# Null keys merged for two heads by one product, and the product of the null values moved into the first iteration

## Chip, cores and metric

One core of a Trainium2 chip runs the whole program. The metric is the device time of one execution in microseconds (us); the time of a kernel is the median of its runs.

## What is computed

One decoder layer on x of 16 sequences x 256 tokens x 128 features, in float32: self-attention with 16 heads of 64, cross-attention to a short context, and a feed-forward that is linear, each followed by a layer norm. The change touches the self-attention alone. Cut to what matters:

```python
q = (xn @ w_q)                      # xn: layer norm of x, times gamma; 16 heads x 64
k, v = split(xn @ w_kv)
nk, nv = null_kv[:, :, 0], null_kv[:, :, 1]       # 2 null keys and values per head
k, v = concat([nk, k]), concat([nv, v])
q, k = l2norm(q) * q_scale, l2norm(k) * k_scale
sim  = q @ k.T * 8 + alibi, causal                # 256 x 258 per head
out  = (softmax(sim) @ v) @ w_out
```

The null keys and null values don't depend on the sequence. So the kernel folds them into weights once: `wn` (128 x 32) is w_q times the normed null keys, so that xn @ wn gives the raw scores of all 32 null keys (16 heads x 2); `null_v` (32 x 128) is the null values times w_out, so that the null probabilities times `null_v` give their share of the output.

## The kernel before

Five instruction streams (TensorE PE, VectorE DVE, ScalarE ACT, GpSimd POOL and the DMA queue of SyncE) are written out by hand, each in program order, and wait for each other by semaphores. A prologue prepares the weights and the first two sequences; then a loop of 16 iterations, one a sequence, runs the stages of several sequences interleaved (scores of sequence i, projections of i+1 and i+2, cross-attention of i-1, feed-forward of i-2); a short tail finishes the last ones.

PSUM has eight banks. `take(bank, read_by, value)` on PE waits until the engine that last read the bank has done so, and notes who will read it next: whoever writes into bank T0 after the null values waits for `nullv_copied`.

The part that the change touches is in the prologue, in PE's order: transposes and projections of sequence 0, `turn_null_keys` (one transpose of the normed null keys; ACT copies the result into `nkT`, 128 rows = 64 features twice, 32 columns), transposes of sequence 1 and its projections 0 to 3, `merged_nulls`, `null_values`, `project_nulls(0)`, then projections 4 to 7 of sequence 1, the values of sequence 0, and the transposes `turn_qk` of sequence 0. Iteration 0 begins behind that.

- `merged_nulls` (L454) multiplies w_q by the null keys, head by head: 16 products, each with 64 rows of weights (even heads in the upper half of the array into bank T0, odd heads in the lower half into T1) and 2 columns. A float32 product stands as two matmuls in the trace, so these are 32 records.
- `split_wn` on DVE (L940) splits the result into a rounded part and the rest: two casts and two subtractions, one per bank. `wn_split` releases PE.
- `null_values` (L464) is 8 accumulating products, 16 records of 128 columns, into bank T0. PE issues it only when `wn_split` has been given, since it takes T0. `copy_null_v` on DVE (L961) reads it.
- `project_nulls(0)` (L510) needs `wn`; ACT copies its result (`copy_nullraw`, L1322), and only then may PE write bank J0 again, which the next projection does.

SP's queue holds all loads of the prologue; those of the null values go into a part of the tile `pr[0]` that the first iteration's scores overwrite.

In iteration 0 PE's order is: scores of the first query tile with `project_v(1, 0..1)` between, `scores(0, 1, 0)`, `project_v(1, 2)`, `scores(0, 1, 1)`, `project_v(1, 3)`, `turn_probs(0, 0)` (transposes into bank T0), `scores(0, 1, 2)`, `turn_probs(0, 1)`, and so on. DVE takes the minimum of each chunk of scores (`mask_scores`, L1030); behind chunk 3 it copies `turn_probs(0, 0)` out of T0 (`copy_pT`, L1056).

Of the kernel before, what the change touches and what calls it, by code (L numbers as in the profile page):

```python
# [32 lines left out]
F32 = mybir.dt.float32  # L33
F32R = mybir.dt.float32r
ALU = mybir.AluOpType
ACT = mybir.ActivationFunctionType
# [77 lines left out]
def program(nc, x, ctxT, gamma, w_q, w_kv, wqT, wvT, wout, nk, nvT, q_scale, k_scale,  # L114
            xwq, xwk, xwv, xbq, xbk, xbv, xwoT, xbo, w1b, w2T, b2, ident_in, dist_in, nullbias_in,
            hmask_in, hmask2_in, out):
    with ExitStack() as ctx:  # L117
# [3 lines left out]
        def sem(name):  # L121
            return ctx.enter_context(nc.semaphore(name))
# [98 lines left out]
        wqk_raw = pr[1][:, 0:8, :].rearrange("p h k -> p (h k)")  # L221
        wv_raw = pr[1][:, 8:12, :].rearrange("p h k -> p (h k)")
        wqT_s = pr[0][:, 0:8, :]
        nvT_s = pr[0][:, 8:10, :].rearrange("p h k -> p (h k)").rearrange("p (c n) -> p c n", c=HP)
        dist = x3[:].rearrange("p t d -> p (t d)")
        nkrow, nksc = (xp[1][0:NN, 2 * k:2 * k + 2, :].rearrange("p h k -> p (h k)") for k in range(2))
        nksq = xp[1][0:NN, 4, :]
# [46 lines left out]
        alibi_ready_dve = sem("alibi_ready_dve")  # L274
        kscale_ready = sem("kscale_ready")
        nkssq_ready = sem("nkssq_ready")
        nkrow_ready = sem("nkrow_ready")
        wsplit_ready = sem("wsplit_ready")
        wn_split = sem("wn_split")
# [151 lines left out]
        def _(pe):  # L431
# [16 lines left out]
            def turn_null_keys():  # L448

                pe.wait_ge(nkrow_ready, 1)  # L450
                take('T0', nkT_copied, 1)
                pe.transpose(psT[0][:, 0:NN], nkrow, ident[0:NN, 0:NN]).then_inc(nkT_ready, 1)

            def merged_nulls():  # L454
                pe.wait_ge(h_loaded, 16 * 2)
                take('T0', wn_split, 1)
                take('T1', wn_split, 1)
                for h in list(range(0, H, 2)) + list(range(1, H, 2)):
                    r = slice(DH * (h % 2), DH * (h % 2) + DH)
                    mm = pe.matmul(psT[h % 2][:, NULLS * (h // 2):NULLS * (h // 2 + 1)], wqT_s[r, h // 2, :],  # L460
                                   nkT[r, NULLS * h:NULLS * (h + 1)], start=True, stop=True)
                mm.then_inc(wn_ready, 1)

            def null_values():  # L464
# [252 lines left out]
            for c in range(4):  # L717
                project_qk(1, c)
            merged_nulls()
            null_values()  # L720
            project_nulls(0)
            for c in range(4, QK_CHUNKS):
                project_qk(1, c)
# [9 lines left out]
            def iteration(i, w, g):  # L733


                d, f, a, c, e, p = stages(i)

                scores(i, 0, 0)
                if c:
                    x1_turn(i - 1)  # L740
                if a:
                    project_v(i + 1, 0)
                scores(i, 0, 1)
                if c:
                    cross_q(i - 1)
                if a:
                    project_v(i + 1, 1)
                scores(i, 1, 0)
                if e:
                    x2_turn(i - 2)  # L750
                if a:
                    project_v(i + 1, 2)
                scores(i, 1, 1)
                if e:
                    feed_forward(i - 2, (i - 2) // 2)
                if a:
                    project_v(i + 1, 3)
                turn_probs(i, 0)
                scores(i, 1, 2)
                turn_probs(i, 1)  # L760
                turn_nulls(i, 0)
                weigh_values(i, 0)
                turn_probs(i, 2)
                scores(i, 1, 3)
                weigh_values(i, 1)
                turn_probs(i, 3)
                weigh_values(i, 2)
                weigh_values(i, 3)
                if c:
                    cross_scores(i - 1, 0)  # L770
                if i == 0:
                    context_kv()
                if f:
                    xn_turn(i + 2)
                join_heads(i, 0, 0)
                join_heads(i, 0, 1)
                weigh_nulls(i, 0)
                turn_probs(i, 4)
                turn_probs(i, 5)
                turn_nulls(i, 1)  # L780
                if c:
                    cross_scores(i - 1, 1)
                if f:
                    project_qk(i + 2, 0)
                for k in range(4, PC):
                    weigh_values(i, k)
                    if k + 2 < PC:
                        turn_probs(i, k + 2)
                    if w and k == 5:
                        merge_ffn(g)  # L790
                    if f and k == 4:
                        project_qk(i + 2, 1)
                    if a and k in (5, 7):
                        turn_qk(i + 1, k - 5)
                        turn_qk(i + 1, k - 4)
                    if f and k == 6:
                        project_qk(i + 2, 2)
                    if w and k == 7:
                        turn_ffn(g)
                    if f and k == 8:  # L800
                        project_qk(i + 2, 3)
                    if k == 9:
                        join_heads(i, 1, 0)
                        if f:
                            project_qk(i + 2, 4)
                if c:
                    turn_cross_probs(i - 1, 0)
                    turn_cross_probs(i - 1, 1)
                if f:
                    project_qk(i + 2, 5)  # L810
                join_heads(i, 1, 1)
                weigh_nulls(i, 1)
                if a:
                    turn_qk(i + 1, 4)
                    turn_qk(i + 1, 5)
                if c:
                    weigh_cross_values(i - 1, 0)
                    turn_cross_probs(i - 1, 2)
                    turn_cross_probs(i - 1, 3)
                if a:  # L820
                    turn_qk(i + 1, 6)
                    turn_qk(i + 1, 7)
                if f:
                    project_qk(i + 2, 6)
                if c:
                    weigh_cross_values(i - 1, 1)
                if f:
                    project_qk(i + 2, 7)
                if c:
                    merge_cross_heads(i - 1)  # L830
                if f:
                    project_nulls(i + 2)
# [22 lines left out]
        def _(dve):  # L855
# [55 lines left out]
            def split_wqk(c):  # L911
# [5 lines left out]
                dve.tensor_tensor(wqk_lo[:, col], wqk_raw[:, col], wqk_hi[:, col].bitcast(F32),  # L917
                                  ALU.subtract).then_inc(wsplit_ready, 1)

            def null_squares():  # L920
                dve.wait_ge(n_loaded, 16 * 3)
                steps.mark(dve.tensor_tensor(nksq, nkrow[:, 0:DH], nkrow[:, 0:DH], ALU.mult))
                steps.mark(dve.scalar_tensor_tensor(out=nksc[:, 0:DH], in0=nksc[:, 0:DH],
                                                    scalar=-ATTN_SCALE * SEED_SCALE, in1=nksc[:, DH:2 * DH],
                                                    op0=ALU.mult, op1=ALU.mult))
                steps.wait(dve)
                steps.mark(dve.tensor_reduce(nkst[:, 0:1], nksq, AX.X, ALU.add))
                steps.wait(dve)
                dve.tensor_scalar(nkst[:, 1:2], nkst[:, 0:1], 1e-24, None, ALU.max).then_inc(nkssq_ready, 1)
# [9 lines left out]

            def split_wn():  # L940
                dve.wait_ge(wn_ready, 1)
                hi, lo = (w[:].rearrange("p (c r n) -> p c r n", r=2, n=NULLS) for w in (wn_hi, wn_lo))
                ps = [psT[r][:, 0:NN // 2].rearrange("p (c n) -> p c n", n=NULLS) for r in range(2)]
                for r in range(2):
                    steps.mark(dve.tensor_copy(hi[:, :, r, :], ps[r]))
                steps.wait(dve)
                for r in range(2):
                    last = dve.tensor_tensor(lo[:, :, r, :], ps[r], hi[:, :, r, :].bitcast(F32), ALU.subtract)
                    if r == 0:
                        steps.mark(last)  # L950
                last.then_inc(wn_split, 1)

            def split_wv(c):
                dve.wait_ge(vo_loaded, 16 * 2)
# [175 lines left out]
            split_wqk(2)  # L1130
            split_wqk(3)
            ln1_begin(1)
            null_squares()
            norm_null_keys()
            ln1_end(1)
# [10 lines left out]
            floor_squares(1)  # L1146
            split_wn()
            norms(0, 1)
            copy_null_v()
            scale_rows()  # L1150
            dve.wait_ge(b_loaded, 16)
            null_scores(0)
# [14 lines left out]
            def iteration(i, w, g):  # L1167
# [13 lines left out]
                for k in range(8):  # L1181
                    mask_scores(i, 1, (k,))
                    if k == 1:
                        if p:
                            sum_squares(i + 1, 1, 1)
                            floor_squares(1)
                        denominators(i, 0)
                    if k == 3:
                        if e:
                            add_h2(i - 2)  # L1190
                        copy_pT(i, 0)
                    if k == 5:
                        copy_pT(i, 2)
# [70 lines left out]
        def _(act):  # L1264
# [23 lines left out]

            def copy_nkT():
                act.wait_ge(nkT_ready, 1)  # L1290
                act.activation(nkT[:], psT[0][:, 0:NN], ACT.Copy).then_inc(nkT_copied, 1)

            def context_kv():
                act.wait_ge(g_loaded, 16 * 14)
# [429 lines left out]
```

## Time and profile before

| | |
|---|---|
| median of 3 runs | 915.85 us (914.98 to 917.3) |
| the profiled execution | 922.4 us, span 920.6 us |
| mean granted clock of TensorE | 0.961 |
| PE busy | 804.6 us, 87% of the span |
| DVE busy | 716.6 us, 78% |
| ACT busy | 663.2 us, 72% |
| POOL busy | 424.2 us, 46% |

Times in rows are microseconds from the start of the span, durations too unless ns is written. A row of a timeline gives the start, the duration from the first to the end of the last of the merged instructions, engine, line of the kernel, operation, output <- inputs, shapes and how many; in brackets the idle time of the engine before it, and who ended it. PEclk is the granted clock of TensorE in a stretch: 1.00 is the upper of its two levels (2.4 GHz) and 0.50 the lower (1.2 GHz).

### The profile page before, as it was taken

Reading aid. Unit: us, or ns where it says so; the run is one execution under the profiler, and the core shown is the slowest. Engines: PE = TensorE matmul, PEld = TensorE weight load, DVE = VectorE, ACT = ScalarE, POOL = GpSimd, SP = SyncE. Lnnn points to the kernel's source line nnn. Section 1 sums busy time; section 2 is a strip of 40 time slices with the busy share of each in tenths; the row PEclk is TensorE's granted clock in tenths of the full one; section 3 lists DMA queues with packets and bytes.
Section 4 is the critical chain, followed back from the end, with each engine's and each line's share of the span. In section 5 each row is a group of like instructions: output and inputs, shape, how many; then the busy total and the mean of one; then the engine's idle time right before and its main releaser. Section 6 shows DMA issues by size and latency. Waiting matters only on the chain. (4 is left out here: it accounts for less than half of the span.)

```text
span 920.6 us, 19543 instructions
## 1 busy us (share of the span) xinstructions
PE 804.6 (87%) x6469; PEld 582.9 (63%) x6469; DVE 716.6 (78%) x2504; ACT 663.2 (72%) x1994; POOL 424.2 (46%) x356
## 2 busy tenths in 40 slices
PE   5879989898998989898998989898998989888953
PEld 3657657575666757576675757566675757566622
DVE  6574686988879797888969797888969787887644
ACT  4386777959687786968777786968778695857521
POOL 0317063463717365472727356371836447273511
PEclk9599999999999999999999999999999999999965
DMA  6000001000100001000100001000100000000000
GB/s 204 11 6 2 12 2 36 7 2 11 31 12 7 13 7 36 1 6 14 30 13 7 13 7 31 6 7 13 27 16 7 7 7 25 7 7 7 7 1 12
DMA packets 26418, 15.62 MB, mean 17 GB/s; under 512 B 4304, under 2 KB 25552, under 8 KB 26320
## 3 DMA queue, kind: packets, MB, share of 16 engines
q1 hardware_dynamic: 26320, 14.38, 5.5%
q8 instruction: 53, 0.87, 0.4%
q14 instruction: 45, 0.37, 0.1%
HBM read 12.27 MB, written 2.10 MB: 16 GB/s over the span
## 5 line engine op out<-in xcount | busy, mean ns | idle before, releaser
L1578 POOL TENSOR_TENSOR pr<-pr,rden 128x512 f32<-128x512 f32 x192 | 192.9, 1039 | 170.3 <-DVE rden L1045 170.3
L1350 ACT ACTIVATE pr<-pr,nmin 128x256 f32<-128x256 f32 (+1 forms) x512 | 225.4, 447 | 0.0
L1030 DVE CUSTOM_DVE_ANT_0 pr<-psS,alibi,nullmin 128x256 f32<-128x256 f32 (+1 forms) x512 | 180.3, 413 | 16.9 <-PE psS L555 16.8
L577 PE MATMUL psT<-ident,pr 128*128 128x128 f32 x768 | 123.4, 287 | 18.5 <-POOL pr L1578 18.5
L555 PE MATMUL psS<-kT,qT 64*128 64x256 f32 (+1 forms) x1024 | 111.2, 345 | 32.1 <-DVE nmin L1030 30.4
L1569 POOL TENSOR_TENSOR qk<-qk,rn 128x1024 f32<-128x1024 f32 x64 | 121.0, 1910 | 32.7 <-DVE rn L883 32.7
L577 PEld LDWEIGHTS psT<-ident,pr 128*128 128x128 f32 x768 | 81.5, 142 | 54.9 <-POOL pr L1578 26.7
L555 PEld LDWEIGHTS psS<-kT,qT 64*128 64x128 f32 x1024 | 78.6, 188 | 58.6 <-issue 56.6
L1308 ACT ACTIVATE qk<-psJ 128x512 f32<-128x512 f32 x128 | 75.4, 591 | 47.4 <-PE psJ L445 47.1
L1350 ACT ACTIVATION_READ_ACCUMULATOR pr<-pr,nmin 128x1 f32 x512 | 99.0, 193 | 0.0
L986 DVE TENSOR_REDUCE ssq<-sq 128x16 f32<-128x1024 f32 x64 | 77.6, 1213 | 26.3 <-ACT sq L1316 26.3
L1611 POOL TENSOR_TENSOR x1b<-x,bo 128x256 f32<-128x256 f32 x16 | 11.7, 732 | 167.0 <-DVE r L1102 154.3
L1380 ACT ACTIVATE xp<-xp 128x1024 f32<-128x1024 f32 x32 | 33.9, 1059 | 74.4 <-DVE xp L1090 74.4
L600 PE MATMUL psY<-pT,val 128*64 128x128 f32 x1024 | 78.6, 284 | 2.9 <-ACT aoT L1336 2.5
L1585 POOL TENSOR_TENSOR xp<-xp,xrden 128x1024 f32<-128x1024 f32 x32 | 60.9, 1904 | 43.8 <-DVE xrden L1097 43.7
L537 PE MATMUL psS<-ident,qk 128*128 128x128 f32 x512 | 70.1, 276 | 3.4 <-DVE qT L1020 2.5
L600 PEld LDWEIGHTS psY<-pT,val 128*64 128x64 f32 x1024 | 53.9, 136 | 29.6 <-issue 19.3
L1367 ACT ACTIVATE pT<-psT 128x512 f32<-128x512 f32 x112 | 65.5, 584 | 6.5 <-PE psT L577 6.5
L443 PE MATMUL psJ<-wqk_hi,xnT_hi 128*128 128x512 f32 x128 | 63.8, 499 | 5.3 <-DVE xnT_lo L980 3.0
L1316 ACT ACTIVATE sq<-qk 128x1024 f32<-128x1024 f32 x64 | 65.8, 1052 | 0.4
L537 PEld LDWEIGHTS psS<-ident,qk 128*128 128x128 f32 x512 | 56.7, 140 | 9.6 <-DVE qT L1020 3.6
L1270 ACT ACTIVATE ln_small<-ln_small 128x2 f32<-128x2 f32 x64 | 12.7, 199 | 69.3 <-DVE ln_small L875 69.3
(147 smaller groups left out, 1691.9 us busy)
## 6 DMA issues: line engine op xcount, KB each, us to landing
w1s<-w1b SPq DMA_DIRECT2D x8, 258.0 KB, 2.9
xres<-x SPq DMA_DIRECT2D x16, 128.0 KB, 2.1
w2s<-w2T SPq DMA_DIRECT2D x8, 256.0 KB, 3.2
out<-x SPq DMA_DIRECT2D x16, 128.0 KB, 1.8
xin<-x SPq DMA_DIRECT2D x15, 128.0 KB, 2.3
pr<-w_kv SPq DMA_DIRECT2D x2, 512.0 KB, 5.1
pr<-w_q SPq DMA_DIRECT2D x1, 512.0 KB, 3.6
wo<-wout SPq DMA_DIRECT2D x1, 512.0 KB, 7.7
```

The costliest lines, as they stand in the source:

```text
L537: mm = pe.transpose(psS[isk][:, P * j:P * (j + 1)], qk[n % 2][t][:, col:col + P], ident[:])
L555: mm = pe.matmul(psS[score_bank(t, c)][:, keys * j:keys * (j + 1)], qT[r, h // 2, P * t:P * (t + 1)], kT[r, h // 2, 0:keys], start=True, s ...
L577: mm = pe.transpose(psT[c % 2][:, P * j:P * (j + 1)], pr[t][:, h, P * kt:P * (kt + 1)], ident[:])
L600: mm = pe.matmul(bank[r, P * pair:P * (pair + 1)], val[b % 2][:, kt, DH * h:DH * (h + 1)], pT[c % 4][:, P * j:P * (j + 1)], start=(kt == 0 ...
L986: steps.mark(dve.tensor_reduce(ssq[:, t, H * half:H * (half + 1)], sq[:, HD * half:HD * (half + 1)].rearrange("p (h d) -> p h d", d=DH), A ...
L1030: dve.tensor_tensor_reduce(pr[t][:, h, :], psS[score_bank(t, c)][:, keys * j:keys * (j + 1)], alibi[:, h, SEQ - keys:SEQ], 1.0, nullmin[:, ...
L1308: act.activation(qk[n % 2][t][:, 512 * j:512 * (j + 1)], psJ[c % 2][:], ACT.Copy).then_inc(qk_copied_act, 1)
L1316: act.activation(sq[:, col], qk[n % 2][t][:, col], ACT.Square).then_inc(qk_squared, 1)
L1350: act.activation(pr[t][:, h, :], pr[t][:, h, :], ACT.Exp, bias=nmin[:, t, h:h + 1], scale=-1.0, accum_out=dparts[:, t, h, 0:1]).then_inc(e ...
L1367: act.activation(pT[c % 4][:], psT[c % 2][:], ACT.Copy).then_inc(pT_copied_act, 1)
L1569: pool.tensor_tensor(v, v, rn[:, t, H * k:H * (k + 1)].unsqueeze(2).broadcast_to([P, H, DH]), ALU.mult).then_inc(qk_normed, 1)
L1578: pool.tensor_tensor(pr[t][:, hs, :], pr[t][:, hs, :], rden[:, t, hs].unsqueeze(2).broadcast_to([P, heads, P * (t + 1)]), ALU.mult).then_i ...
```

## The change

- `merged_nulls` becomes 8 products, one for each pair of heads: 128 rows of weights (both heads), 4 columns, all into bank T0. For that `nkT` holds a block layout: in each pair's four columns the first two have the even head's key in rows 0 to 63 and zeros below, the last two the odd head's key in rows 64 to 127 and zeros above. DVE clears `nkT` early in the prologue (`clear_nkT`), and ACT copies two halves with a stride in place of the whole.
- `split_wn` becomes one cast and one subtraction of 32 columns.
- `null_values` moves from the prologue to iteration 0, between `project_v(1, 3)` and `turn_probs(0, 0)`; `copy_null_v` moves on DVE to the place behind chunk 3 of `mask_scores(0, 1)`, ahead of `copy_pT(0, 0)`. So that the loaded null values live long enough, their load goes into a part of `xp[1]`.

```diff
-        nvT_s = pr[0][:, 8:10, :]...
+        nvT_s = xp[1][:, 8:12, :]...
+        nkT_cleared = sem("nkT_cleared")
             def turn_null_keys():
-                take('T0', nkT_copied, 1)
+                take('T0', nkT_copied, 2)
             def merged_nulls():
                 take('T0', wn_split, 1)
-                take('T1', wn_split, 1)
-                for h in list(range(0, H, 2)) + list(range(1, H, 2)):
-                    r = slice(DH * (h % 2), DH * (h % 2) + DH)
-                    mm = pe.matmul(psT[h % 2][:, NULLS * (h // 2):NULLS * (h // 2 + 1)], wqT_s[r, h // 2, :],
-                                   nkT[r, NULLS * h:NULLS * (h + 1)], start=True, stop=True)
+                for c in range(HP):
+                    pair = slice(2 * NULLS * c, 2 * NULLS * (c + 1))
+                    mm = pe.matmul(psT[0][:, pair], wqT_s[:, c, :], nkT[:, pair], start=True, stop=True)
             merged_nulls()
-            null_values()
             project_nulls(0)
...
                     project_v(i + 1, 3)
+                if i == 0:
+                    null_values()
                 turn_probs(i, 0)
...
+            def clear_nkT():
+                dve.memset(nkT[:], 0.0).then_inc(nkT_cleared, 1)
             def split_wn():
-                (two casts, two subtractions: one of each per bank)
+                steps.mark(dve.tensor_copy(wn_hi[:], psT[0][:, 0:NN]))
+                steps.wait(dve)
+                dve.tensor_tensor(wn_lo[:], psT[0][:, 0:NN], wn_hi[:].bitcast(F32), ALU.subtract).then_inc(wn_split, 1)
             ln1_begin(1)
+            clear_nkT()
             null_squares()
             norms(0, 1)
-            copy_null_v()
             scale_rows()
                     if k == 3:
+                        if i == 0:
+                            copy_null_v()
                         copy_pT(i, 0)
             def copy_nkT():
-                act.activation(nkT[:], psT[0][:, 0:NN], ACT.Copy).then_inc(nkT_copied, 1)
+                act.wait_ge(nkT_cleared, 1)
+                for r in range(2):
+                    rows = slice(DH * r, DH * (r + 1))
+                    act.activation(nkT[rows, ...][:, :, r, :], psT[0][rows, ...][:, :, r, :],
+                                   ACT.Copy).then_inc(nkT_copied, 1)
```

## Rows read from the trace of the kernel before

**Rows 1.** Windows: busy us of each engine (instructions), granted clock, DMA share, GB/s
```profile
30.00:40.00 10.00, 9.27 (x48) 8.32 (x47) 3.33 (x12) 0.74 (x3) 3.76 (x2) 0.50 0.01 2
43.00:44.00 1.00, 1.00 (x4) 0.74 (x4) 0.00 (x0) 0.32 (x2) 0.00 (x0) 0.62 0.00 0
50.00:60.00 10.00, 7.99 (x70) 6.34 (x70) 7.76 (x43) 7.60 (x20) 0.00 (x0) 1.00 0.05 14
68.00:69.00 1.00, 1.00 (x6) 0.41 (x4) 0.16 (x1) 1.00 (x5) 1.00 (x2) 0.50 0.00 0
```

**Rows 2.** Timeline of PE in the prologue, 28 to 52 us
```profile
28.64 6.16 PE L460 MATMUL psT<-nkT,pr 64*128 64x2 f32 x32
35.52 3.59 PE L468 MATMUL psT<-wo,pr 128*32 128x128 f32 x16 [0.73 <-DVE wn_lo L948]
39.05 0.40 PE L443 MATMUL psJ<-wn_hi,xnT_hi 128*128 128x32 f32 x1
...
40.83 0.79 PE L443 MATMUL psJ<-wqk_hi,xnT_hi 128*128 128x512 f32 x1 [0.31 <-ACT nullraw L1325]
...
51.07 1.03 PE L537 MATMUL psS<-ident,qk 128*128 128x128 f32 x8
```

**Rows 3.** Timeline of DVE in the prologue, 31 to 40 us
```profile
31.57 0.18 DVE L992 TENSOR_SCALAR ssq<-ssq 128x32 f32<-128x32 f32 x1
34.83 0.26 DVE L945 CAST wn_hi<-psT 128x16 fp32r<-128x16 f32 x2 [3.08 <-PE psT L460]
35.12 0.26 DVE L948 TENSOR_TENSOR wn_lo<-psT,wn_hi 128x16 fp32r<-128x16 f32 x2
...
39.16 0.28 DVE L963 COPY null_v<-psT 32x128 f32<-32x128 f32 x1 [3.23 <-PE psT L468]
```

**Rows 4.** Groups by form, 28 to 42 us: busy us, mean ns of one | idle before
```profile
L460 PEld LDWEIGHTS psT<-nkT,pr 64*128 64x128 f32 x32 | 6.1, 327 | 0.7 <-issue 0.7
...
L444 PEld LDWEIGHTS psJ<-wn_lo,xnT_hi 128*128 128x128 f32 x2 | 0.7, 336 | 0.0
```

**Rows 5.** Timeline of ACT in the prologue
```profile
23.81 0.23 ACT L1270 ACTIVATE lnq<-ssq 128x32 f32<-128x32 f32 x1 [4.73 <-DVE ssq L992]
...
40.55 0.22 ACT L1325 ACTIVATE nullraw<-psJ 128x64 f32<-128x64 f32 x1 [8.27 <-PE psJ L445]
```

**Rows 6.** Timeline of DVE: early prologue, and four small clears later
```profile
15.84 0.15 DVE L879 TENSOR_TENSOR nkst<-nkst 32x1 f32<-32x1 f32 x1 [3.42 <-ACT nkst L1272]
...
54.78 0.53 DVE L1080 MEMSET xwide<- 64x32 f32 x4
```

**Rows 7.** Timeline of POOL in the prologue
```profile
36.01 3.76 POOL L1569 TENSOR_TENSOR qk<-qk,rn 128x1024 f32<-128x1024 f32 x2 [6.63 <-DVE rn L883]
```

**Rows 8.** Timeline of PE in iteration 0, 63 to 84 us
```profile
63.13 1.13 PE L555 MATMUL psS<-kT,qT 64*128 64x256 f32 x8 [1.22 <-DVE nmin L1030]
...
66.78 0.66 PE L577 MATMUL psT<-ident,pr 128*128 128x128 f32 x4 [1.62 <-POOL pr L1578]
67.36 1.84 PE L555 MATMUL psS<-kT,qT 64*128 64x256 f32 x8
...
81.97 1.95 PE L610 MATMUL psY<-wo,aoT 128*128 128x128 f32 x16
```

**Rows 9.** Timeline of DVE in iteration 0, 67 to 70 us
```profile
67.47 0.69 DVE L1056 COPY pT<-psT 128x512 f32<-128x512 f32 x1
69.34 0.48 DVE L1030 CUSTOM_DVE_ANT_0 pr<-psS,alibi,nullmin 128x256 f32<-128x256 f32 x1 [1.18 <-PE psS L555]
```

**Rows 10.** Timeline of PE: the first projections of the prologue
```profile
7.77 0.77 PE L443 MATMUL psJ<-wqk_hi,xnT_hi 128*128 128x512 f32 x1 [1.31 <-DVE xnT_lo L980]
...
12.60 0.60 PE L445 MATMUL psJ<-wqk_hi,xnT_lo 128*128 128x512 f32 x1
13.02 0.41 PE L443 MATMUL psJ<-wqk_hi,xnT_hi 128*128 128x512 f32 x1
13.27 0.40 PE L444 MATMUL psJ<-wqk_lo,xnT_hi 128*128 128x512 f32 x1
```

More of the change, by code:

```diff
@@ L223, in program @@
         wqT_s = pr[0][:, 0:8, :]
-        nvT_s = pr[0][:, 8:10, :].rearrange("p h k -> p (h k)").rearrange("p (c n) -> p c n", c=HP)
+        nvT_s = xp[1][:, 8:12, :].rearrange("p h k -> p (h k)").rearrange("p (c n) -> p c n", c=HP)
         dist = x3[:].rearrange("p t d -> p (t d)")
@@ L941, in split_wn @@
                 dve.wait_ge(wn_ready, 1)
[L942 to L945, printed above, removed]
+                steps.mark(dve.tensor_copy(wn_hi[:], psT[0][:, 0:NN]))
                 steps.wait(dve)
[L947 to L951, printed above, removed]
+                dve.tensor_tensor(wn_lo[:], psT[0][:, 0:NN], wn_hi[:].bitcast(F32), ALU.subtract).then_inc(wn_split, 1)
             def split_wv(c):
@@ L1290, in copy_nkT @@
                 act.wait_ge(nkT_ready, 1)
-                act.activation(nkT[:], psT[0][:, 0:NN], ACT.Copy).then_inc(nkT_copied, 1)
+                act.wait_ge(nkT_cleared, 1)
+                for r in range(2):
+                    rows = slice(DH * r, DH * (r + 1))
+                    act.activation(nkT[rows, :].rearrange("p (c r n) -> p c r n", r=2, n=NULLS)[:, :, r, :],
+                                   psT[0][rows, 0:NN].rearrange("p (c r n) -> p c r n", r=2, n=NULLS)[:, :, r, :],
+                                   ACT.Copy).then_inc(nkT_copied, 1)
             def context_kv():
```

## The prediction, as put on record before the changed kernel ran

> **What bounds the kernel now.** The page shows PE as the busiest engine, 87% of the span, but the change touches only some ten microseconds of the prologue and one place of the first iteration, so a share over the span says nothing here. I read the windows of the first 80 us, then the timelines of PE, DVE and ACT there side by side, then the waits. The windows show where the prologue is slow: from 30 to 40 us PE is busy 9.27 of 10 us, while DVE does 3.33 and ACT 0.74, and TensorE's granted clock is 0.50, its lower level [rows 1]. The timelines show why the others do so little: DVE is done with the squares at 31.75 and then sits 3.08 us until PE's merged products end; it sits 3.23 us more until the null values end [rows 3]; ACT sits 8.27 us until `project_nulls(0)` is there [rows 5]. PE runs through `merged_nulls`, waits 0.73 us for the split, runs `null_values` and begins `project_nulls` at 39.05; the next projection waits for ACT's copy and begins at 40.83 [rows 2]. So between 28.64 and 40.83 one chain sets the time: merged products, split, null values, null projection, its copy. From 40.83 on, PE, ACT and DVE wait in the waits view only for each other, for no DMA and not for POOL; whatever this chain gives up, all that follows is early by, through the loop to the end.
>
> **Merged products.** Before, 32 records take the time from 28.64 to 34.83, where DVE begins to read: 6.19 us, 0.193 us a record [rows 2, 3]. After, 16 records remain. What does one of 128 rows cost? A weight load of 64 rows and 128 columns takes 327 ns, one of 128 rows and 128 columns at the same clock 336 ns [rows 4]: the number of rows makes no difference that matters. The nearest other spacing is that of `null_values`, 3.59/16 = 0.224 us at the same clock [rows 2]; if each record paid twice for twice the rows, it would be 0.387. I take 0.193: 16 x 0.193 = 3.09 us, the product would be there at 28.64 + 3.09 = 31.73, and DVE comes from its own work at 31.57 + 0.18 = 31.75 [rows 3]. Both at once, so the split starts at about 31.75, and the gain is 34.83 - 31.75 = 3.08 us. It can't be more, as DVE then is the later one. Bounds: 2.6 us at 0.224, nothing at 0.387.
>
> **Split.** Two casts and two subtractions run from 34.83 to 35.38 [rows 3]. One of each, of 32 columns instead of 16, takes about half of 0.26 and the gap: I take 0.38, which saves 0.17 us (bounds 0 and 0.28).
>
> **Null values out of the prologue.** PE begins `project_nulls` where `null_values` began: 39.05 - 35.52 = 3.53 us earlier [rows 2]. DVE no longer stops for `copy_null_v` (39.16) [rows 3]; it then goes through `scale_rows` and waits for the same copy of ACT, which moves with PE.
>
> Sum in the prologue: 3.08 + 0.17 + 3.53 = 6.78 us. The null projection starts at 32.27, the projection of 40.83 at 34.05.
>
> **What costs nothing there.** Clearing `nkT` is one small DVE instruction (four clears of 64x32 took 0.53 together, 0.13 each); it stands ahead of the squares of the null keys, and behind these DVE sits 3.42 us for ACT [rows 6]. Without that cover it would cost 0.13 us. The copy of the null keys in two halves adds a second ACT instruction, smaller than the one of 0.22 us at 40.55; ACT sits 4.73 us between the copy and its next instruction at 23.81, and PE reads `nkT` only at 28.64 [rows 2, 5]. Without the cover: 0.22. The wait for the clear, which stands on DVE ahead of the rows that it needs, is over before ACT comes to it; behind it on ACT's queue stand the seeds at 23.81. The load of the null values keeps its place in SP's queue and its size; only the tile differs. POOL's norm of the second query tile, released by `norms(0, 1)` behind the split, can start 3.25 us earlier, from 36.01 to 32.8, and take the same 3.76 [rows 7]; PE reads it only in the transposes that begin at 51.07 [rows 2], now 44.3, so it stays covered by 7 us. DVE work that it may slow by running beside it stands ahead of a wait of DVE for ACT's squares.
>
> **Where the null values come back.** In iteration 0 PE sits 1.62 us, from 65.16 to 66.78, until POOL's first probabilities are there [rows 8]. `null_values` fits into this gap and a little more: at the upper clock 16 records of 128 columns took 1.95 us [rows 8], so it runs from 65.16 to 67.11 (on the old time axis). The cost is the new wait: `turn_probs(0, 0)` takes the same bank and must wait for `copy_null_v`. DVE comes to that copy behind chunk 3, where it did `copy_pT` at 67.47 [rows 9]; with 0.28 us for the copy [rows 3] and 0.14 from its end to PE's next (35.38 to 35.52) [rows 2, 3], the transposes begin at 67.89 and not 66.78: 1.11 us late. Behind them in PE's queue stand `scores(0, 1, 2)`, for which DVE already sits 1.18 us at 69.34 [rows 9], `turn_probs(0, 1)` and the transpose of the null probabilities, for which ACT then waits. So the delay reaches the others. How much of it stays depends on the clock: before, it stands at 0.50 in these microseconds [rows 1], behind PE's idle gap, and the eight score products take 1.84 us and not 1.13 [rows 8]. With the gap filled the clock may stay up, which gives back 0.71 us there and some more in the transposes behind. Bounds: 0 (all given back) and 2.5 us (the lower clock for the null values too: 3.59 from 65.16, then copy and hand-over, 69.2 against 66.78). I take 0.7, between nothing and the whole 1.11, nearer to the latter since an idle gap of 0.78 remains.
>
> **The clock in the prologue.** Before, the clock rises at 43.8 (0.62 in the slice from 43 to 44) [rows 1], 2.9 us after the dense projections begin at 40.83 [rows 2]. The first time, the products get short at 13.02, 5.25 us after they began at 7.77 [rows 10]. A product of 512 columns starts 0.42 us behind the one before it ahead of that rise (12.60 to 13.02), 0.25 behind it (13.02 to 13.27) [rows 10]: 40% less. So a rise that comes 2.35 us later costs 2.35 x 0.4 = 0.95 us; one that is already there at 34.05 gains 2.9 x 0.4 = 1.2 us. I take a loss of 0.3. The Trainium skill ("TensorE: Matmul & The Clock Gate", What's actually happening) says that the throttled state is the default and that activity releases it. This speaks against the change, which takes 3.59 us of matmuls away from just ahead of the dense stretch; the trace agrees only so far that the clock stayed at 0.50 through those matmuls [rows 1], so they alone did not lift it.
>
> **Sum.** 6.78 - 0.7 - 0.3 = 5.8 us. The profiled execution took 922.4 us, so 916.6 by its own measure; it lies 6.55 us above the median of the runs, 915.85, and I take the same 5.8 from that: 910.1 us. Three runs scatter over 2.3 us (914.98 to 917.3), about what a measurement of this kernel can tell from no change is 0.3%, 2.75 us: the bounds are 913.1 and 918.6.
>
> **The rivals.**
> - *Late clock.* The rise comes as late as the first time, or later: the 0.3 becomes 0.95, or twice that if the rise comes 4.7 us later: 910.8 to 911.7. For it: the removed matmuls, and the 5.25 us [rows 10]. Against it: 2.9 us the second time. 0.2. It is the skill's rule named above worked out from rows.
> - *The wait in iteration 0 at its full price.* 1.11 to 2.5 us lost in place of 0.7: 910.5 to 911.9. For it: the lower clock at 68 us [rows 1]. Against it: the filled gap. 0.15.
> - *The merge does not shorten the products,* because a record of 128 rows costs twice that of 64: gain 0.17 + 3.53 - 1.0 = 2.7, 913.15 us. Against it: 327 and 336 ns [rows 4]. 0.07.
> - *Slower than before.* The clock does not rise until the first scores of the loop are done. Between 43.8 and 60 PE did its work at the upper level, 7.99 us of it from 50 to 60 alone [rows 1], at that rate 13 us in all; each microsecond of it takes 0.42/0.25 - 1 = 0.68 more at the lower level [rows 10]. 13 x 0.68 = 8.8, and 6.78 - 0.7 - 8.8 gives 918.6 us, 2.7 slower. It decides against the change from 8.9 us of such work on (6.08/0.68). Against it: both dense stretches so far lifted the clock within 5.25 us. 0.03.
>
> My own case, near 910, has 0.55. Best case: no loss in iteration 0 and an early rise, 6.78 + 1.2 = 8.0, 907.9 us, and a scatter of 1. The range is 906.9 to 913.0. Faster by over 0.3%: all of my case, of the late clock and of the full wait but for scatter, with a little of the merge rival: 0.88. Within 0.3%: the rest of that rival and half of the last, with scatter: 0.09. Slower: 0.03.
>
> **What would show it.** In the changed kernel's timeline: 16 records at `merged_nulls` in about 3.1 us, DVE's idle time ahead of the cast near nothing instead of 3.08, `project_nulls` at 32.3 and the next projection at 34.1; the first scores of the loop 6 to 7 us earlier; in iteration 0 a DVE copy of `null_v` ahead of `copy_pT`, with PE waiting for it some 0.8 us, and the clock there. Wrong would be: records of 0.3 us or more, a clock that rises more than 5 us after the projections resume, or an iteration 0 that loses more than 2.5 us.

## The result

The changed kernel takes 915.33 us (median of 20 runs, 913.68 to 918.56), the kernel before beside it 918.85 us (20 runs, 914.79 to 922.35). The ratio is 0.9963, with a 95% interval of 0.9947 to 0.9979: faster by 3.4 us (1.9 to 4.9), not by 5.8. The time itself was forecast at 910.1 and came out 5.2 us above. Some 3.0 us of that is the reference (the median of 20 runs against that of the first three, 915.85), 2.3 us the gain.

Executions of one and the same kernel differ by several microseconds here, by where TensorE's clock rises and falls, and mostly lie in two groups: in the three sets of runs of the kernel before that stood beside the timed experiments, 34 of 75 lie below 917.5 us, 29 above 920 and 12 between.

The profiled execution of the changed kernel took 918.56 us, the slowest of its 20, and 3.84 less than the profiled one of the kernel before (922.4). Its prologue came out nearly as the sum had it. Timeline of PE, 28 to 52 us, the answer to [rows 2]:

```profile
28.50 3.41 PE L460 MATMUL psT<-nkT,pr 128*128 128x4 f32 x16
32.42 0.39 PE L444 MATMUL psJ<-wn_hi,xnT_hi 128*128 128x32 f32 x1 [0.51 <-DVE wn_lo L947]
...
34.19 0.79 PE L444 MATMUL psJ<-wqk_hi,xnT_hi 128*128 128x512 f32 x1 [0.31 <-ACT nullraw L1328]
...
39.48 0.59 PE L444 MATMUL psJ<-wv_hi,xnT_hi 128*128 128x512 f32 x1
...
41.25 1.04 PE L536 MATMUL psS<-ident,qk 128*128 128x128 f32 x8
...
48.48 1.16 PE L554 MATMUL psS<-kT,qT 64*128 64x128 f32 x16 [0.29 <-ACT kT L1344]
```

and the same two steps in the kernel before, timeline of PE, 47 to 56 us:

```profile
47.44 1.04 PE L537 MATMUL psS<-ident,qk 128*128 128x128 f32 x8
...
54.47 1.16 PE L555 MATMUL psS<-kT,qT 64*128 64x128 f32 x16 [0.29 <-ACT kT L1341]
```

The 16 records take 3.41 us, 0.213 each. The null projection begins at 32.42 (forecast 32.27), the next projection at 34.19 (34.05): 6.64 us earlier than before. Of these, 6.19 are left at the first transposes of q and k (41.25 against 47.44; 51.07 in [rows 2] is the third pair), and 5.99 at the first scores of the loop (48.48 against 54.47).

Timeline of DVE in the same stretch, the answer to [rows 3]:

```profile
31.95 0.19 DVE L945 CAST wn_hi<-psT 128x32 fp32r<-128x32 f32 x1 [0.20 <-PE psT L460]
32.18 0.19 DVE L947 TENSOR_TENSOR wn_lo<-psT,wn_hi 128x32 fp32r<-128x32 f32 x1
...
34.23 0.79 DVE L998 TENSOR_TENSOR newt<-nullraw,rn 128x64 f32<-128x64 f32 x1 [1.20 <-ACT nullraw L1328]
35.05 1.83 DVE L1002 TENSOR_TENSOR nullneg<-newt,nullbias 128x64 f32<-128x64 f32 x1
...
38.73 1.22 DVE L982 TENSOR_REDUCE ssq<-sq 128x16 f32<-128x1024 f32 x1 [0.53 <-ACT sq L1319]
```

DVE's idle time ahead of the cast has gone from 3.08 to 0.20 us, the split takes 0.42. But two small instructions of the null scores, 0.23 us each before, take 0.79 and 1.83. POOL's rows, the answer to [rows 7], show why:

```profile
33.03 1.90 POOL L1572 TENSOR_TENSOR qk<-qk,rn 128x1024 f32<-128x1024 f32 x1 [3.80 <-DVE rn L883]
34.89 1.90 POOL L1572 TENSOR_TENSOR qk<-qk,rn 128x1024 f32<-128x1024 f32 x1
```

POOL's norm starts 3 us earlier, as forecast, and now runs beside them. Its two instructions end at 34.93 and 36.79, DVE's two at 35.02 and 36.88, 0.09 us behind each. The Trainium skill ("SBUF — State Buffer", SBUF: two separate sides) says that a DVE instruction with two inputs in SBUF and a GpSimd instruction that reads SBUF lock each other out for the whole of an instruction; this trace agrees, with the 0.09 us behind each.

Iteration 0, timeline of PE, the answer to [rows 8]:

```profile
59.11 1.93 PE L467 MATMUL psT<-wo,xp 128*32 128x128 f32 x16
61.76 0.63 PE L576 MATMUL psT<-ident,pr 128*128 128x128 f32 x4 [0.72 <-POOL pr L1581]
62.32 1.13 PE L554 MATMUL psS<-kT,qT 64*128 64x256 f32 x8
```

and of DVE, the answer to [rows 9]:

```profile
61.34 0.27 DVE L959 COPY null_v<-psT 32x128 f32<-32x128 f32 x1
62.43 0.69 DVE L1052 COPY pT<-psT 128x512 f32<-128x512 f32 x1 [0.81 <-PE psT L576]
```

The null values take 1.93 us (forecast 1.95). PE then waits 0.72 us. The row names POOL, but POOL began its four instructions on the probabilities at 59.71 and took 4.04 us for all of them, so the first was done about 0.9 us earlier; what ends at 61.61 is DVE's copy of the null values. The scores behind take 1.13 us and not 1.84: the clock stays up, and iteration 0, from its first scores to those of iteration 1, takes 52.7 us against 53.3. In iteration 1 the gap stands unfilled in both kernels (1.69 us here, 1.68 before). Timeline of PE:

```profile
113.58 0.66 PE L576 MATMUL psT<-ident,pr 128*128 128x128 f32 x4 [1.69 <-POOL pr L1581]
114.17 1.31 PE L554 MATMUL psS<-kT,qT 64*128 64x256 f32 x8
...
119.26 2.08 PE L554 MATMUL psS<-kT,qT 64*128 64x256 f32 x8
```

and the windows around it (the granted clock is third from the end):

```profile
112.00:115.00 3.00, 1.42 (x12) 1.11 (x12) 2.83 (x12) 3.00 (x13) 2.51 (x3) 1.00 0.00 0
115.00:122.00 7.00, 6.67 (x37) 4.11 (x33) 2.92 (x12) 4.78 (x18) 5.93 (x5) 0.51 0.00 1
```

In this execution the clock falls behind that gap and stays low for 6.8 us: iteration 1 takes 55.4 us against 53.2. Iterations 2 to 13 take the same in both kernels (52.0, then 53.1 and 51.7 by turns). So of 6.0 us at the first scores 4.3 are left at the start of iteration 14 (785.5 against 789.8). Iteration 14 takes 47.7 us against 47.3, and 3.84 us are left at the end. These 0.4 us belong to the merge: every profile with it has 47.7 there, and every profile without it, the move alone included, 47.3. They begin at one instruction of DVE (`r`, the residual sum, L1058), which starts 0.95 us behind the start of PE's two records in e7 (822.81, 823.76) and 0.59 in e13 of the kernel before (824.84, 825.43); why is not shown.

### The profile page after: what moved, and what is told of

Read it like the earlier page. It is cut to its first block and busy times, and to the rows that moved or that the text cites. A ratio compares the mean times of both kernels' runs of the same rounds, so it can differ in the third digit from the quotient of the medians.

```text
span 916.8 us, 19511 instructions
## 1 busy us (share of the span) xinstructions
PE 802.3 (88%) x6453; PEld 580.9 (63%) x6453; DVE 719.1 (78%) x2503; ACT 663.8 (72%) x1995; POOL 424.6 (46%) x356
## 5 line engine op out<-in xcount | busy, mean ns | idle before, releaser
L1311 ACT ACTIVATE qk<-psJ 128x512 f32<-128x512 f32 x128 | 75.6, 592 | 47.3 <-PE psJ L446 47.1
```

What stands on the lines that cost most here:

```text
L1311: act.activation(qk[n % 2][t][:, 512 * j:512 * (j + 1)], psJ[c % 2][:], ACT.Copy).then_inc(qk_copied_act, 1)
```

## The experiments

**Where in the kernel, and which part.** Four kernels beside 35 runs of the kernel before (median 917.11).

The kernel before once more:

> The kernel before once more, for a second profile and for the clock of each run. Two theories of why 6.6 us gained by the start of iteration 1 leave 3.5 us in the medians. Theory A (clock in the loop): the prologue takes the same time in every execution; runs differ by stretches of lower clock inside the 16 iterations. It expects the first scores of the loop at 54 to 55 us here as in the first profile, whatever the total. Theory B (clock in the prologue): in the faster executions of the kernel before, the null values lift the clock ahead of the projections, so the change takes a lift away. It expects, if this execution is a fast one (915 us), a rise before 41 us and the first scores before 53 us.

918.11 us (12 runs). The profiled execution took 918.8 and not 915, so theory B's case did not come up as it was put, though its clock rose before 41 us; and the first scores stand at 52.7 and not at 54.5, so theory A's "the prologue takes the same time in every execution" falls. Its timeline of PE:

```profile
35.24 3.59 PE L468 MATMUL psT<-wo,pr 128*32 128x128 f32 x16 [0.73 <-DVE wn_lo L948]
...
40.30 0.50 PE L443 MATMUL psJ<-wqk_hi,xnT_hi 128*128 128x512 f32 x1 [0.31 <-ACT nullraw L1325]
```

Here the clock rises at 39.6, right behind the null values, and the projections run at the upper level from their first product on, against 2.9 us at the lower one in the execution that the prediction read.

The merge alone (the null values stay in the prologue):

```diff
             merged_nulls()          # 8 products over the block layout
+            null_values()
             project_nulls(0)
...
-                if i == 0:
-                    null_values()
...
             norms(0, 1)
+            copy_null_v()
...
-                        if i == 0:
-                            copy_null_v()
```

> The merge alone: 8 products over the block layout, the null values stay in the prologue between split and null projection. The sum of the prediction gives 3.08 + 0.17 = 3.25 us (ratio 0.9965). Theory A: the ratio lies between 0.995 and 0.998, less gain than of the whole change. Theory B: the null values still lift the clock, so the merge alone keeps all of its gain and is as fast as the whole change or faster (0.996 or below).

Ratio 0.9996 (0.9974 to 1.0017), 917.29 us. Both theories expected more; theory B's 0.996 is outside.

The move alone (16 products of one head each, null values in iteration 0):

```diff
             merged_nulls()          # 16 products of one head
-            null_values()
             project_nulls(0)
...
+                if i == 0:
+                    null_values()   # copy_null_v on DVE and the load into xp[1] as in the change
```

> The move alone: the null values go to iteration 0, the 16 products of one head each stay. The sum of the prediction gives 3.53 - 0.7 - 0.3 = 2.5 us (ratio 0.9973). Theory A: 0.996 to 0.998. Theory B: the loss of the lift eats the gain: 0.999 to 1.002.

Ratio 0.9965 (0.9938 to 0.9992), 914.83 us: as much as the whole change, as A expected; B's 0.999 to 1.002 is touched only by the end of the interval. The means of the runs say it less sharply than these ratios: 918.38 us for the 35 of the kernel before, 917.55 with the merge alone, 915.94 with the move alone, so 0.8 and 2.4 us. So over many executions the move brings most of the gain and the merge little, though in the profile that the prediction read the merge was worth 3 us.

The changed kernel with PE's idle gap filled in iterations 1 to 15:

```diff
+            def fill_gap(n):
+                need(pe, *read['T0'])
+                for p in range(n):
+                    pe.matmul(psT[0][:, 0:P], wo[:, p, :], ident[:], start=True, stop=True)
...
+                if i:
+                    fill_gap(5)
                 turn_probs(i, 0)
```

> The changed kernel with 5 products (10 records, about 1.2 us at the upper clock) whose result nobody reads, placed in iterations 1 to 15 where PE sits idle ahead of turn_probs(i, 0). Theory A: the stretches of lower clock in the loop go, the runs draw together and the ratio to the kernel before falls to 0.991 to 0.995. Theory B: the loop's clock is not the point; ratio 0.996 to 0.998 and the same scatter as the changed kernel.

Ratio 0.9979 (0.9957 to 1.0), 916.68 us. In its profile the clock does not fall between 38.9 and 837.6 us, yet the runs are no faster and scatter as before. Theory A expected 0.991 to 0.995, so it falls in this too. The test is not a clean one, though: in iteration 15 the clock falls at 837.6, the 10 records of the fill take 2.34 us there (841.24), and PE's next long wait comes 2.1 us later in the iteration than in a second profile of the changed kernel (e7, below). So e4 by itself can't exclude that up to 2 us were gained in the loop and lost again there.

**With the clock held up.** Products that nobody reads were put where PE sits idle, in both kernels.

```diff
+            def warm(n):    # as in the prologue; 512 columns each
+                for p in range(n):
+                    pe.matmul(psY_bank[:], wqk_hi[:, 0:P], wqk_hi[:, 0:512], start=True, stop=True)
...
             turn_null_keys()
+            warm(6)
             xn_turn(1)
+            warm(6)
-            for c in range(4):
+            for c in range(2):
+                project_qk(1, c)
+            warm(13)
+            for c in range(2, 4):
                 project_qk(1, c)
             merged_nulls()
+            warm(7)         # 12 in the changed kernel
```

In the loop stand the 5 products of the kernel above (in e5 in iteration 0 too, where e6 has the null values), in iteration 15 twice 4, in the tail 2 to 11 between the steps of PE.

> The kernel before with products that nobody reads put where PE sits idle (prologue behind the null-key transpose, behind the transposes and first projections of sequence 1, behind the merged products; the loop ahead of turn_probs(i, 0); the last iteration and the tail), so that the clock has no idle gap to fall in. Theory A+B (the clock eats the gain, in the prologue, the loop and the tail): granted clock 0.99 or more from 13 us on, scatter under 1.5 us, and 905 to 912 us; the null values take 1.95 and not 3.59 us, the 32 merged records end before DVE is done with its squares at 31.75. Rival (the gain is lost in work that the new order puts on the path, whatever the clock): its distance to e6 is the same 3.5 us as between the plain kernels.

> The changed kernel with the same products. Clock theory: with the clock up, merging is hidden behind DVE (both versions split at about 31.8 us) and only the null values at the upper clock leave the prologue, 1.95 + 0.2 us, of which iteration 0 takes back up to 1.1: 1 to 2.2 us below e5. Rival: 3.5 us below e5.

911.99 us (908.8 to 915.65, ratio 0.9915, 0.9882 to 0.9948) and 908.57 us (908.27 to 910.99, ratio 0.9884, 0.9858 to 0.9909). The distance of the medians, 3.4 us, is the rival's. But the profiles show that the pair differs in more than the change. Timeline of PE in e5:

```profile
27.43 3.31 PE L460 MATMUL psT<-nkT,pr 64*128 64x2 f32 x32
30.67 3.36 PE L499 MATMUL psY<-wqk_hi 128*128 128x512 f32 x7
33.95 1.98 PE L468 MATMUL psT<-wo,pr 128*32 128x128 f32 x16
```

In e5 the clock still falls at 30.7, at the end of the records of the merged products. The seven unread products behind them then run at the lower level, and the null values have to wait for them until 33.95, though DVE's split is done earlier; the clock falls once more in the tail, at 894.3. In e6 it does not fall until 904.8. The two quickest runs, both with a mean granted clock of 0.999, take 908.80 and 908.27, 0.5 apart.

e5 was mended by splitting the short records:

```diff
                 for h in list(range(0, H, 2)) + list(range(1, H, 2)):
                     mm = pe.matmul(psT[h % 2]..., nkT[r, ...])
+                    if h == H - 2:
+                        warm(3)
-            warm(7)
+            warm(4)
```

> e5 with three of the unread products put between the even and the odd heads of the merged products (and three fewer behind them), since in e5 the clock fell behind the 32 short records. Clock theory: no fall in the prologue, null values at 1.95 us, null projection at about 34.3 and first scores near 47.8 us, total within 1.5 us of e6 (908.6): with the clock up the change is worth little. Rival (work, not clock): 3.5 us above e6 as e5 is, 912.

914.7 us (ratio 0.9953, 0.9928 to 0.9978): outside what either theory expected, and slower than e5. Timeline of PE in e8:

```profile
26.98 1.94 PE L460 MATMUL psT<-nkT,pr 64*128 64x2 f32 x16
28.85 1.35 PE L501 MATMUL psY<-wqk_hi 128*128 128x512 f32 x3
30.14 3.57 PE L460 MATMUL psT<-nkT,pr 64*128 64x2 f32 x16
...
35.64 3.62 PE L470 MATMUL psT<-wo,pr 128*32 128x128 f32 x16
```

and its windows:

```profile
28.00:31.00 3.00, 3.00 (x16) 2.29 (x16) 2.97 (x4) 0.63 (x1) 0.99 (x1) 0.70 0.02 5
31.00:35.00 4.00, 4.00 (x16) 3.78 (x17) 1.30 (x9) 0.46 (x2) 0.08 (x1) 0.50 0.00 0
```

PE shows no idle time, yet the clock falls, at 29.2, within the records of 2 columns and the three products between them. The second half of the records then takes 3.57 us against 1.94 for the first. The merge may thus have a second effect. In all four profiles in which the 32 short records began at the upper level, the clock fell within them or right behind them (29.2 us in e8, 30.7 in e5, 31.1 in e15 and 31.4 in e13, the last two of the kernel before); with 16 records and unread products behind them it stayed up in the profile of e6, and the mean granted clock was 0.999 in five of its six runs. But in e7, the changed kernel without such products, it fell behind the 16 records too (32.8), where PE had sat idle for 1.34 us. So the effect is suggested and not shown, and no two kernels here differ in the change alone with the clock up throughout.

**The collision with POOL.** e6 showed DVE late: in it the null scores take 1.71 and 1.83 us, and PE sits for DVE's copy. Timeline of PE in e6:

```profile
27.59 1.84 PE L460 MATMUL psT<-nkT,pr 128*128 128x4 f32 x16
...
41.48 1.16 PE L548 MATMUL psS<-ident,qk 128*128 128x128 f32 x8 [0.97 <-DVE qT L1046]
```

```diff
             scale_rows()
-            dve.wait_ge(b_loaded, 16)
-            null_scores(0)
             ln1_begin(2)
...
             copy_qT(0, 2)
+            dve.wait_ge(b_loaded, 16)
+            null_scores(0)
             copy_qT(0, 3)
```

> e6 with the null scores of sequence 0 on DVE moved from ahead of the statistics of sequence 2 to the place ahead of the last copy of qT. In e6 they run beside POOL's norm of the second query tile and take 1.71 + 1.83 us, and PE then sits 0.97 us for DVE. Theory C (the earlier start of POOL collides with DVE): the two take 0.22 each at the new place, PE's wait falls to about 0.2, first scores 0.7 to 0.9 us earlier than in e6 (45.7 to 45.9), total 907.6 to 908. Rival (the path there is ACT's squares): first scores as in e6, 46.6, total 908.5.

907.63 us (907.17 to 910.54, ratio 0.9887, 0.9853 to 0.9921). Timeline of DVE in e9:

```profile
43.29 0.22 DVE L1028 TENSOR_TENSOR newt<-nullraw,rn 128x64 f32<-128x64 f32 x1
43.54 0.23 DVE L1032 TENSOR_TENSOR nullneg<-newt,nullbias 128x64 f32<-128x64 f32 x1
```

and of PE:

```profile
40.30 1.16 PE L548 MATMUL psS<-ident,qk 128*128 128x128 f32 x8 [0.21 <-DVE qT L1046]
```

Away from POOL the two take 0.22 and 0.23, PE's wait falls from 0.97 to 0.21, and the first scores come at 45.4 against 46.6. Of these 1.2 us 0.4 were there already at the merged products (27.20 against 27.59); 0.8 is the collision, read from one profile of each kernel. It is on the path in these two, where the clock is up. e9 has the lowest median of all kernels here, 11 us below the kernel before beside it (918.87). Most of that comes with the unread products, as e6 shows, and its distance to e6 (0.9) is within the scatter of six runs each; the ratios, 0.9887 and 0.9884, show none.

> The changed kernel with the same move of the null scores and nothing else. Theory C says the collision is on the path only where the clock rises early; where it rises near 39.9 us DVE still sat 0.53 us for ACT. So 0 to 0.5 us below the changed kernel (915.3 to 915.6), not to be told from it.

915.17 us (ratio 0.9968, 0.9945 to 0.9992): not to be told from the changed kernel, as expected.

**More executions of both kernels.** A second profile of the changed kernel:

> The changed kernel once more, for a second profile. Clock theory: null projection at 32.3 to 32.5 us as in the first, the first scores at 48 to 50 us, and the total set by how many stretches of lower clock fall behind that; 913 to 919 us. Rival (work, not clock): the same total as in the first profile, 918.6, within 1 us.

915.59 us (10 runs); the profiled execution took 914.11, 4.5 us less than the first, so the rival falls. The clock rises at 29.4, falls at 32.8 and rises at 36.2; the first scores come at 46.9, somewhat before the range expected, and no iteration is longer than 53.2.

Five further executions of the kernel before, to find one with an early rise:

> One more profile of the kernel before. Clock theory: the start of the first scores goes with the rise of the clock: 54.5 us if it rises near 43.8 (total about 922), 52.7 if near 39.6 (918 to 919), and 48 to 51 if it rises within the merged products, near 29 (about 915.5). Rival: the first scores stand at 54.5 or 52.7 also in an execution of 915.5.

> A look at one more execution of the kernel before, to catch one of its fast group (915 to 917 us), which none of three profiles shows. Clock theory: in a fast execution the clock rises near 29 us, within the 32 merged records, so that these and the null values run at the upper level, and the first scores start at 48 to 51 us. Rival: first scores at 52 us or later, and the fast group comes from the loop or the tail.

> As the look before it: first scores at 48 to 51 us with a rise near 29 us if the execution takes 915 to 917 us; 52 to 55 us with a rise at 39 to 47 us if it takes 918 to 923 us.

e14 and e15 had the same expectation as e13; e15 missed it in part, as its clock rose at 24.3, was low again from 31.1 to 41.4, and the first scores came at 51.7 for 918.43 us. All profiled executions of the two kernels, from the timelines of PE and the windows, in microseconds:

| kernel | time | clock rises in the prologue at | merged records take | projection behind the nulls starts | first scores start | iteration 14 starts |
|---|---|---|---|---|---|---|
| before, first profile | 922.4 | 43.8 | 6.16 | 40.83 | 54.5 | 789.8 |
| before, e14 | 922.55 | 46.7 | 6.16 | 40.73 | 55.0 | 789.5 |
| before, e11 | 922.62 | 46.8 | 6.16 | 40.70 | 55.0 | 789.6 |
| before, e12 | 921.74 | 44.6 | 6.16 | 41.29 | 54.9 | 789.6 |
| before, e1 | 918.8 | 39.6 | 6.16 | 40.30 | 52.7 | 787.6 |
| before, e15 | 918.43 | 24.3 (low 31.1 to 41.4) | 3.31 | 38.02 | 51.7 | 786.3 |
| before, e13 | 915.58 | 28.0 (low 31.4 to 34.8) | 3.31 | 36.39 | 48.8 | 783.4 |
| changed, first profile | 918.56 | 39.9 | 3.41 | 34.19 | 48.5 | 785.5 |
| changed, e7 | 914.11 | 29.4 (low 32.8 to 36.2) | 2.29 | 33.23 | 46.9 | 781.4 |

This shows where most of the gain went. In the kernel before, the first scores start anywhere from 48.8 to 55.0 us, and the total goes with it; the loop adds the same to all of them but for the first two iterations. e13 is what the clock theory expected of an execution with an early rise. Its timeline of PE:

```profile
28.01 3.31 PE L460 MATMUL psT<-nkT,pr 64*128 64x2 f32 x32
32.05 3.26 PE L468 MATMUL psT<-wo,pr 128*32 128x128 f32 x16 [0.73 <-DVE wn_lo L948]
35.23 0.28 PE L443 MATMUL psJ<-wn_hi,xnT_hi 128*128 128x32 f32 x1
...
36.39 0.51 PE L443 MATMUL psJ<-wqk_hi,xnT_hi 128*128 128x512 f32 x1 [0.31 <-ACT nullraw L1325]
...
41.71 1.03 PE L537 MATMUL psS<-ident,qk 128*128 128x128 f32 x8
...
48.77 1.16 PE L555 MATMUL psS<-kT,qT 64*128 64x128 f32 x16 [0.29 <-ACT kT L1341]
```

of DVE:

```profile
30.94 0.18 DVE L992 TENSOR_SCALAR ssq<-ssq 128x32 f32<-128x32 f32 x1
31.36 0.26 DVE L945 CAST wn_hi<-psT 128x16 fp32r<-128x16 f32 x2 [0.23 <-PE psT L460]
```

and its windows:

```profile
28.00:31.00 3.00, 3.00 (x32) 2.99 (x31) 2.93 (x5) 1.54 (x2) 0.75 (x1) 1.00 0.00 0
31.00:35.00 4.00, 3.27 (x18) 2.74 (x19) 1.12 (x8) 0.46 (x2) 2.47 (x2) 0.57 0.02 4
```

The changed kernel beside it, timeline of PE in e7:

```profile
32.08 0.28 PE L444 MATMUL psJ<-wn_hi,xnT_hi 128*128 128x32 f32 x1 [1.34 <-DVE wn_lo L947]
...
33.23 0.80 PE L444 MATMUL psJ<-wqk_hi,xnT_hi 128*128 128x512 f32 x1 [0.31 <-ACT nullraw L1328]
...
39.82 1.04 PE L536 MATMUL psS<-ident,qk 128*128 128x128 f32 x8
...
46.88 1.16 PE L554 MATMUL psS<-kT,qT 64*128 64x128 f32 x16 [0.29 <-ACT kT L1344]
```

In e13, at the upper level, the 32 records take 3.31 us and not 6.16, and DVE waits only 0.23 us for them: the merge has no more than these 0.23 us to gain. In e15, where they take 3.31 us too, DVE does not wait for them at all. The null values stand behind them mostly at the lower level here (3.26 us; 3.59 in e15), so the move still gains about 3.2 us: 33.23 against 36.39 where e7 and e13 are compared. But e7 runs its first projections at the lower level, until 36.2, and e13 none: from the projection to the first transposes of q and k it is 6.59 us in e7 and 5.32 in e13, and 1.9 us are left at the first scores, 1.5 at the end. Pair by pair, the two profiles of the changed kernel lie 4 to 8 us below the executions of 922 us, and e7 lies 1.5 below e13.

## Why the prediction was wrong

- **The step that failed** is the one that carried the sum over: "the profiled execution took 922.4 us ... it lies 6.55 us above the median of the runs, 915.85, and I take the same 5.8 from that". That distance was the sign that the profiled execution was not like the three runs, and the three were by luck among the faster ones: with 17 more the median 915.85 became 918.85, which alone is 3.0 of the 5.2 us by which the time was missed. The profiled execution had the clock at 0.50 through all of the null products [rows 1]; in the one profiled near 915.5 (e13) the clock rises at the start of the merged products, and the terms of the sum are not the same there. The merge's 3.08 us shrink to 0.23, and over 12 runs e2 measured 0.9996 (0.9974 to 1.0017). So the 5.8 us, a sum for the one profiled execution, became 3.4 over many.
- **The clock's term** (a loss of 0.3 us) asked only when the clock would rise in the changed kernel, and took its rise in the kernel before as given. "They alone did not lift it" held for that execution; in e1 the clock rises just behind the null values. In the changed kernel's first profile the rise comes 5.7 us behind the start of the dense projections: the rival of the late clock, and one of the signs that the prediction had named for being wrong. Its price up to the transposes was 0.45 us (7.06 instead of 6.61 us from the projection on) and not 0.95: in the kernel before PE waits 0.56 us there for ACT's copy, ahead of 45.96, and in the changed kernel it does not. Another 0.2 us went until the first scores (7.23 instead of 7.03).
- **The prologue's terms** were right for an execution at the lower level: 6.78 forecast, 6.64 measured against the profile of before. A record of 128 rows costs 0.213 us against 0.193 of 64; the rival that it costs twice falls.
- **"It stays covered"** was wrong by one neighbour: the earlier start of POOL has no reader that waits, but DVE's null scores beside it take 2.62 instead of 0.46 us. In the first profile 0.53 us of DVE's wait for ACT's squares remained, so nothing was lost there; with the clock up it costs 0.8 us (e9 against e6).
- **Iteration 0**, put at 0.7 us lost, gained 0.6 in the profile that it was compared with, as the filled gap kept the clock up; against the six other profiles of the kernel before, whose iteration 0 takes 52.5 or 52.6, the 52.7 and 52.6 of the changed kernel's two profiles lose at most 0.2. The wait for the copy is there (0.72 us).
- **The loop** was held to carry the gain through unchanged. From iteration 2 to 13 it does, and iteration 14 takes 0.4 us of it in every profile with the merge. Iteration 1 took 2.2 us of it in one execution, when the clock fell behind its gap, and nothing in the other. So the 5.8 us of the sum came to 3.84 even between the two first profiles: 0.5 too little at the first scores (5.99 of 6.48), 0.6 gained in iteration 0 in place of 0.7 lost, 2.2 lost in iteration 1 and 0.4 in iteration 14 (the last 0.1 in the tail and by rounding).

## What to carry to other kernels

Before taking a sum from one profiled execution, compare that execution's time with the plain runs; where it lies outside them, its clock in the stretch that is changed is a particular case, and each term has to be worked out at both levels. Work removed from PE at the lower level counts only if no other engine is the later one at the upper level: in e13 DVE's squares ended only some 0.2 us ahead of the unmerged products. And a step that is released earlier should be checked not only for who reads it but for who now runs beside it.

## What the runs showed of the hardware

- In seven profiled executions of one kernel the clock's rise in the prologue stands anywhere from 24.3 to 46.8 us, and the first scores move by 6.2 us. The Trainium skill ("TensorE: Matmul & The Clock Gate", What's actually happening) says that the number of matmuls at the lower clock differs from run to run of the same kernel and that the penalty is under 1% of a typical span; the traces agree (6.2 us are 0.7% of 920), and it was nearly twice the gain that was to be measured.
- The clock can fall while PE shows no idle time: in e8 it fell at 29.2 us, with PE busy 3.00 of the 3.00 us around it, behind 16 records of 2 columns.
- DVE's 0.23 us instructions with both inputs in SBUF ended 0.09 us behind the POOL instruction beside them, twice.

Open are what sets the moment of the rise in an execution, what delays DVE in iteration 14 once the products are merged, and what the change is worth with the clock up throughout in both kernels.
